# Window attention: the bias of the guard scores as a wide moving operand, ahead of the waits for q and k

## What was changed

Each 64-column bias matmul of the guard scores, with the bias as the stationary operand and the mirror as the moving one, is gone. In its place the bias table is the moving operand, 512 columns at a time, against a stationary doubled identity, one matmul for each half of the output partitions, eight an image. The bias keeps its mirrored key order, so the matmul on q and k reads its keys backwards, and accumulates onto the bias. The bias matmuls of both halves stand ahead of the waits for q and k, and the wait for `exp1` stands between them. A copy of the doubled identity in float16 is made once.

```diff
+        twice_ident16 = sb("twice_ident16", [2 * WS, WS], F16)
...
+            def guard_bias(c):
+
+                for g in (2 * c, 2 * c + 1):
+                    at = (g % 2) * 512
+                    by_parity = bias[:, :, QH * g * WS:QH * (g + 1) * WS].rearrange("p w (r b i) -> p w r b i", r=2, b=2)
+                    for b in range(2):
+                        pe.matmul(s_b[c][b * WS:(b + 1) * WS, at:at + 512].rearrange("p (w r i) -> p w r i", w=NW, r=2),
+                                  twice_ident16[:], by_parity[:, :, :, b], start=True, stop=False)
+
             def guard_scores(c, buf):
 
                 for g in (2 * c, 2 * c + 1):
                     for w in range(NW):
                         for r in range(2):
                             at = ((g % 2) * 8 + w * 2 + r) * WS
-                            h = QH * g + 2 * r
-                            pe.matmul(s_b[c][:, at:at + WS],
-                                      q_spread[0:STACK, buf, g, w, 2 * r:2 * r + 2, :].rearrange("p r i -> p (r i)"),
-                                      k_stack[0:STACK, buf, g, window(w)], start=True, stop=False)
-                            mm = pe.matmul(s_b[c][:, at:at + WS], bias[:, w, h * WS:(h + 2) * WS],
-                                           mirror16[:], start=False, stop=True)
+                            mm = pe.matmul(s_b[c][:, at:at + WS],
+                                           q_spread[0:STACK, buf, g, w, 2 * r:2 * r + 2, :].rearrange("p r i -> p (r i)"),
+                                           k_stack[0:STACK, buf, g, window(w)][:, ::-1],
+                                           start=False, stop=(w == NW - 1 and r == 1))
                 return mm
...
+                wait(pe, ev["exp0"], st.last(WSM))
+                guard_bias(0)
+                wait(pe, ev["exp1"], st.last(WSM))
+                guard_bias(1)
+                pe.wait_ge(s_q_stack, 16 * COPIES * st.this(WSM))
                 pe.wait_ge(s_k_stack, 16 * COPIES * st.this(WSM))
-                pe.wait_ge(s_q_stack, 16 * COPIES * st.this(WSM))
-                wait(pe, ev["exp0"], st.last(WSM))
                 guard_scores(0, buf).then_inc(ev["g0"], 1)
-                wait(pe, ev["exp1"], st.last(WSM))
                 guard_scores(1, buf).then_inc(ev["g1"], 1)
...
                     dve.tensor_copy(mirror16[:], c_("mirror"))
+                    dve.tensor_copy(twice_ident16[:], c_("twice_ident"))
```

## The computation

```python
qkv = (part @ qkv_w.T + qkv_b).reshape(n * NW, WS, 3, N_HEAD, HEAD_DIM)
q, k, v = (qkv[:, :, 0] * SCALE, qkv[:, :, 1], qkv[:, :, 2])
attn = jnp.einsum('wihd,wjhd->whij', q, k)
bias = bias_table[REL_IDX].transpose(2, 0, 1)
attn = attn.reshape(n, NW, N_HEAD, WS, WS) + bias[None, None] + MASK[None, :, None]
attn = jax.nn.softmax(attn, axis=-1).reshape(n * NW, N_HEAD, WS, WS)
out = jnp.einsum('whij,wjhd->wihd', attn, v).reshape(n * NW, WS, c)
```

## Where the time went without the edit

| what | value |
|---|---|
| time, median of 3 runs | 333.26 us (331.38 to 334.41) |
| the profiled execution: its time, its span | 333.52 us, 331.7 us |
| TensorE matmuls busy | 257.6 us (78%) |
| TensorE weight loads busy | 184.9 us (56%) |
| VectorE busy | 177.8 us (54%) |
| ScalarE busy | 149.3 us (45%) |
| GpSimd busy | 106.5 us (32%) |
| mean granted TensorE clock | 0.923 of full speed |
| chain of waits that ended last, by engine | PE 39%, DMA 24%, DVE 15%, issue 8% |

### One profiled run, no edit

How to read it: one execution, slowest core, us unless ns; L and a number is a source line. 1 busy time by engine, 2 the same in 40 slices (tenths; PEclk the granted TensorE clock), 3 DMA queues, 4 the chain that set the end, 5 groups by cost and what they waited for, 6 DMA issues and landing times.

```text
span 331.7 us, 9052 instructions
## 1 busy us (share of the span) xinstructions
PE 257.6 (78%) x3548; PEld 184.9 (56%) x3548; DVE 177.8 (54%) x497; ACT 149.3 (45%) x358; POOL 106.5 (32%) x67
## 2 busy tenths in 40 slices
PE   0655678887999889999998899999989584847444
PEld 0433557574867566767766576757675453533221
DVE  4254355556667565758565666666655628243111
ACT  2446147466555636464746474656545222400100
POOL 2981206061514332341506060515152405231110
PEclk9999599899999999999999999999999969695676
DMA  5743433737677767776877777787878473045432
GB/s 146 221 171 69 84 84 71 151 88 147 171 177 175 170 163 175 157 190 159 190 168 166 159 178 170 176 182 181 181 179 171 134 167 96 19 117 130 105 104 85
DMA packets 57469, 48.33 MB, mean 146 GB/s; under 512 B 22100, under 2 KB 50644, under 8 KB 57300
## 3 DMA queue, kind: packets, MB, share of 16 engines
q1 hardware_dynamic: 57428, 47.77, 60.8%
HBM read 35.49 MB, written 12.12 MB: 144 GB/s over the span
## 4 chain that ended last, share of the span: by engine, by line
PE 39%; DMA 24%; DVE 15%; issue 8%; SPq 6%; ACT 3%; POOL 2%; POOLq 0%; DVEq 0%; ACTq 0%
PE bank L427 11%; DMA xn_scratch<-xn 8%; DMA stack<-xn_scratch 7%; PE bank L504 4%; SPq L303 3%; DVE neg_max L705 3%; DMA q_scratch<-q_split 3%; DMA k_stack<-k_scratch 3%; POOL rstd L984 2%; DMA q_spread<-max_t 2%; PE bank L552 2%; PE bank L522 2%; PE bank L436 2%; DVE xn L681 2%; DVE attn L695 2%
## 5 line engine op out<-in xcount | busy, mean ns | idle before, releaser
L984 POOL TENSOR_TENSOR rstd<-var_eps,minus_half 128x4 f32<-128x4 f32 x22 | 23.1, 1051 | 177.4 <-DVE var_eps L672 177.4
L990 POOL TENSOR_TENSOR p_lo<-p,p_hi 128x1024 f16<-128x1024 f32 x32 | 67.7, 2136 | 32.5 <-DVE xn L681 22.9
L427 PE MATMUL bank<-stack,conv_w 128*32 128x256 f32 x768 | 55.9, 430 | 14.2 <-DMA stack<-xn_scratch 12.3
L705 DVE TENSOR_REDUCE neg_max<-bank 128x16 f16<-128x1024 f32 x32 | 38.9, 1219 | 28.5 <-PE bank L457 28.5
L864 ACT ACTIVATE p<-bank 128x1024 f32<-128x1024 f32 x32 | 32.8, 1024 | 23.0 <-PE bank L442 22.9
L427 PEld LDWEIGHTS bank<-stack,conv_w 128*32 128x32 f32 x768 | 23.9, 120 | 34.2 <-DMA stack<-xn_scratch 14.1
L869 ACT ACTIVATE squared<-x_all 128x256 f32<-128x256 f32 x48 | 19.9, 415 | 50.3 <-DVE x_all L717 31.1
L454 PE MATMUL bank<-k_stack,q_spread 96*128 96x64 f16 x512 | 35.6, 195 | 5.6 <-DMA k_stack<-k_scratch 5.6
L454 PEld LDWEIGHTS bank<-k_stack,q_spread 96*128 96x128 f16 x512 | 34.2, 100 | 8.7 <-DMA k_stack<-k_scratch 8.4
L457 PE MATMUL bank<-mirror,bias 128*128 128x64 f16 x512 | 35.5, 195 | 0.0
L457 PEld LDWEIGHTS bank<-mirror,bias 128*128 128x128 f16 x512 | 34.0, 100 | 1.0 <-issue 0.3
(11 more groups left out here) (90 smaller groups left out, 472.5 us busy)
## 6 DMA issues: line engine op xcount, KB each, us to landing
stack<-xn_scratch SPq DMA_DIRECT2D x96, 161.0 KB, 3.3
q_spread<-q_scratch SPq DMA_DIRECT2D x48, 256.0 KB, 4.3
xn_scratch<-xn SPq DMA_DIRECT2D x32, 162.0 KB, 2.9
k_stack<-k_scratch SPq DMA_DIRECT2D x48, 64.0 KB, 4.4
q_scratch<-q_split SPq DMA_DIRECT2D x16, 128.0 KB, 3.6
k_scratch<-k_split SPq DMA_DIRECT2D x16, 128.0 KB, 3.4
out_ct<-out_sb SPq DMA_DIRECT2D x16, 128.0 KB, 3.1
x_all<-in_x SPq DMA_DIRECT2D x1, 1024.0 KB, 13.2
```

The costliest lines, as they stand in the source:

```text
L427: mm = pe.matmul(dst[QC * g:QC * (g + 1)], weights[:, dy, g, :], stack[:, g, dy:dy + SIDE, 0:SIDE], start=(dy == 0), stop=(dy == TAP - 1))
L705: dve.tensor_reduce(neg_max[:, cut], s_b[c][:].rearrange("p (a j) -> p a j", j=WS), AX_X, ALU.max, negate=True).then_inc(ev[f"max{c}"], 1)
L984: pool.tensor_tensor(rstd[:], var_eps[:], minus_half[:], ALU.pow).then_inc(batch_ev["rstd"], 1)
L990: pool.tensor_tensor(p_lo[:, wx, :], p[:, wx, :], p_hi[:, wx, :], ALU.subtract).then_inc(ev[f"plo{wx}"], 1)
```

## Forecast, written ahead of the run

TensorE's fixed order, with steps of about 15.5 us ending on close chains (convolution stacks, q and k, or row maxima), was taken as the bound; 5 x 0.4 - 2 x 0.8 gave about +0.4 us, forecast 332.8 us, range 329.0 to 336.0.

## On the chip

Run time went up by 2.0%.

The change made the kernel slower: 340.13 us (median of 6 runs, 339.11 to 342.42) against 334.31 us (median of 6, 331.38 to 336.83). The ratio is 1.0196 with a 95% interval of 1.0132 to 1.026. Ratios are formed from the fast executions of each kernel alone, so they differ a little from the quotient of the medians. The profiled execution, at 342.42 us, is the slowest of the six, so single amounts read from it lean to the high side.

A forecast was written before the change was run, and what follows sets the result against it.

The forecast's parts named there:

- the sum over the places where the order counts: Passes through a guard-half row maximum on the chain: 5 x 0.4 - 2 x 0.8, or about +0.4 us.
- five steps: Chain passes to a row maximum without a wait for k: first half behind both halves' bias, 0.4 us lost each.
- two steps behind a late k: Chain passes to a row maximum where bias fits into the wait for k: 0.8 us gained each.
- steps that "may ride" on earlier guards: Some steps ending on the reloaded convolution stacks may gain from the guards' earlier end, up to 2 us.
- The 2.0 us forecast for the losses: The loss part of the sum, 5 x 0.4 us, for row maxima passed without a wait for k.
- The wait for k: Late k in eight images, 8.4 us, at most 2.1; bias fits in, halves ready 0.5 and 1.0 us earlier after k.
- 0.4 us a step: First guard half not behind late k: 0.9 + 0.5 = 1.4 us to its end instead of 1.0.
- TensorE's work: Guard bias and scores: eight wide bias matmuls in about 0.9 us, saving only 0.1 us an image.
- Keys read backwards: Guard q and k matmuls at half speed: 1.0 us more an image, about 340 us; slower by over 1%: chance 0.15.
- The first bias pair: Ahead of the second half's bias: covers the rest of the wait for that half's exponential, ending about when projections do.

## Afterwards

### Why the prediction was wrong

**The main cause.** The time is lost because the first half of the guard scores, whose row maximum VectorE must finish before TensorE may go on to the values, was put behind the bias of both halves, in the steps of the first four images. With the second half's bias moved back behind the first half's scores, all else of the change kept, the kernel took 333.58 us (0.9979 of the time before, 0.9943 to 1.0016). With that done in the first four images only it took 332.6 us (ratio 1.000). The old small bias matmuls in the new order took 338.33 us (1.0169). So it is the order, it is those four steps, and it is not the operands. The order costs there in two ways: directly, as a later row maximum, and, as far as the runs show, through stretches in which TensorE ran at half its clock.

**The step that failed: the sum over the places where the order counts.** The prediction took the chain of the kernel before as fixed: five steps would lose 0.4 us each, two steps behind a late k would win back 0.8 us each, about +0.4 us in all, and TensorE's clock stood in the sum at nothing. (On the 333.26 us of before that sum gives 333.7 us; the forecast of 332.8 us lies 0.9 us lower and leans on steps that "may ride" on earlier guards, without a sum.) Three terms have to be told apart.

The losses were real, but in one place only. Three of the five steps lie in the first four images, where the chain of the kernel before has no DMA between 42.8 and 98.0 us and nothing else hides the loop. As an estimate, the first image lost 0.9 us: bias and first half took 42.80 to 45.46, 2.66 us, where the kernel before went from 40.44 to 42.18, 1.74 us, both with matmuls as slow as at half the clock. Images 0 to 4 lost 1.5 us more (60.15 us with the order of the change, 58.61 us with the second half's bias put back, both at full clock). That makes 2.4 us. The 2.0 us forecast for the losses comes near it by luck, since its other two steps lie where the loss did not show.

The gains did not offset them. The wait for k, 8.4 us before, went from the trace. But from image 4 on the kernel before already took 15.7 to 15.9 us a step in the mean, because waits on the DMA come in between its 15.1 us steps, and the longer loop of the change, 15.62 us, fits into that. Losses and gains together left 141.1 us for images 4 to 13, against 141.6 and 142.6 us before. A gain of about a microsecond may lie in that, but the two traces of the kernel before differ by as much, so it is not shown.

TensorE's clock was left out. In the profiled execution the change ran the projections of images 1, 2 and 3 at half the clock; in one of these steps they took 3.69 us instead of 2.01 us. With the idle time at the start of these steps filled with unused matmuls they ran at full clock, the three steps together took 4.8 us less in the profiled executions, and the median was 337.2 us instead of 340.13 us, 2.9 us less (2.3 us by the ratios 1.0128 and 1.0196). With the 2.4 us above that makes 4.7 to 5.3 of the 5.8 us lost. This part is uncertain: the intervals of the ratio with and without the filling meet (1.0068 to 1.0188 and 1.0132 to 1.026), and half the clock showed up in the order of before as well, in one step of each of its two traces. In the profiled executions every unfilled kernel with the order of the change in the first four images had about 10 us at half the clock there, the kernel before 3 and 7 us, the two kernels with the second half's bias put back there none. So the order and the clock go together; that its additional 0.7 us of idle time in each step draws the clock down is argued and was not shown.

**The size of the term.** 0.4 us a step was forecast from 0.9 us for all the bias and 0.5 us for half of the scores. Measured were 0.98 and 0.59 us, 1.59 us to the first maximum instead of 1.05 us; by whole steps it is 15.62 us, where the kernel with the second half's bias put back has 15.16 us.

**What held.** TensorE's work fell by 0.1 us an image, as forecast: bias and guard scores take 1.93 us from their start to that of the next matmul, 2.03 us before. The width did not bring it: with the small bias matmuls in the same place the two take 1.87 us. Two matmuls of 64 columns of the array to the two halves of the output partitions do run side by side, four pairs in 0.98 us. The Trainium skill, "TensorE: Matmul & The Clock Gate", Part 3, says that matmuls on different tiles of the array run at the same time; the trace agrees. Keys read backwards, which the prediction named as the strongest way to a slower kernel at about 340 us, were not the cause: the kernel that kept them was level with the one before, and the 32 matmuls took 0.94 us with them and 0.93 us with keys read forwards. That the measured 340.13 us meets that price is chance.

**What held but for one place.** The first bias pair was to cover the wait for the exponential of the image before, `exp1`. The trace shows two waits for an exponential, 1.9 us in all; the longest took 1.2 us.

### What to carry to other kernels

When one instruction stream is reordered, ask of each piece moved ahead what it now stands in front of: work pulled into a wait that is not there in every step delays the first result that another engine needs in every step. A count of passes in the chain of the old kernel isn't a price list: look stage by stage for what else would pace the loop. Here the longer loop cost nothing where waits on the DMA already set that pace, and was paid in full in the ramp-up of the pipeline, where nothing else was as slow. Of two halves, put the inputs of the first result first, and the other half's share behind it, where the consumer's time covers it.

### What the runs showed of the hardware

TensorE's granted clock had two levels in the traces, full (2.4 GHz) and half (1.2 GHz). In the change it fell to half at the start of three early steps, after idle times of which the last was a wait of 1.28, 1.60 and 1.61 us for the group norm, and the same matmuls then took 0.85 us instead of 0.43 us. With the second half's bias put back behind the first half's scores in the first four images alone, the same three waits, 1.28, 1.60 and 1.61 us, stood before projections at full clock, so that gap alone does not decide. In the step of the first image of the change the granted clock is recorded as full, but its matmuls took 0.85 us a pair, as at half. The Trainium skill, "TensorE: Matmul & The Clock Gate", Part 1, says that the clock follows how busy TensorE has been; that the same projections ran at full clock in the trace with 24 unused matmuls more agrees with it.

One matmul with a moving operand of 512 columns was no cheaper than the four of 64 columns, each with its own weight load, that it replaced: 0.98 us for eight against 0.93 us for 32, both at full clock. The small ones came 29 ns apart (0.93 us over 32), while one of their weight loads took 98 ns in the mean, so the loads overlapped with other work and left the wide form nothing to save.
